# A fused decoder layer: the order of work within a batch's turn

### Which function is being tuned?

```python
x = x + attention(layernorm(x))          # 4 batches, 512 x 512; 16 heads, 4 key groups, causal
x = x + ssm(ctx, layernorm(x))           # selective scan over the context, gated by silu(layernorm(x))
x = x + mlp(layernorm(x))                # mxfp4 weights, 512 -> 2048 -> 512, gelu

# ssm, for one batch: 512 channels, 512 positions, 16 states
u = silu(conv1d(in_proj(ctx)) + conv_b)
dt_low, Bm, Cm = split(x_proj(u))
dt = softplus(dt_proj(dt_low) + dt_b)
state = state * exp(dt * A) + (dt * u) * Bm      # the scan over positions, one row for each of 16 states
y = sum_over_states(state * Cm) + D * u
y = y * silu(z)
```

### What was edited?

- The turn runs from `n = -12` to `UNITS + 7` instead of `-4` to `UNITS + 15`.
- The scan preparation of the next batch is done directly behind the units, in two halves of the channels. The context projection goes to units 25 and 27.
- The output projection of a batch is done in the next turn, at `n = -12` to `-2`, in two groups of two tiles; seven half steps of the scan (feed, scan, ... feed) stand at `n = -9` to `-2`. The last batch's projection is done behind its turn. Gate and the addition of the scan to the stream go to `n = 2` to `7`.
- A row of C is no longer spread by TensorE and copied by ScalarE: the rows are stored once to DRAM, and each is loaded to all partitions by a DMA that ScalarE issues.
- `y` is copied by DMA to the stream buffer `xn` at the end of a turn, and the gate reads it there. The next stream is loaded to `xn` later.
- Steps 0 to 8 use three ring buffers, steps 9 to 15 two (`padded` is free for the context's projection then).
- The inverse row sums and head outputs of two units are handled in one operation each.

```diff
-FIRST, LAST = -4, UNITS + 15
-STEP_FIRST, STEP_LAST = -2, UNITS + 1
-STEP_AT = {STEP_FIRST + j * (STEP_LAST - STEP_FIRST) // (2 * NS - 1): divmod(j, 2) for j in range(2 * NS)}
-HALVES = [UNITS + k for k in (5, 6, 7, 9, 11, 13, 14, 15)]
-WO_TILES = ((0, 1), (2,), (3,))
+FIRST, LAST = -12, UNITS + 7
+EARLY = (-9, -8, -7, -6, -5, -4, -2)
+STEP_LAST = UNITS - 1
+LATE = 2 * NS - len(EARLY)
+STEP_AT = {n: divmod(j, 2) for j, n in enumerate(EARLY)}
+STEP_AT.update({j * STEP_LAST // (LATE - 1): divmod(len(EARLY) + j, 2) for j in range(LATE)})
+HALVES = (-12, -11, -10, -9, -8, -6, -4, -2)
+WO_TILES = ((0, 1), (2, 3))
+RING_OF = [s % 3 if s < 9 else (s - 9) % 2 for s in range(NS)]
+INP_AT = (UNITS - 7, UNITS - 5)
...
+                def park(i):
...
+                    sp.wait_ge(*summed(i, 16 * NS))
+                    sp.sem_inc(issued, 1)
+                    sp.dma_start(parked, y[:, :, :]).then_inc(y_parked.sem, 16)
...
                         if s >= 0 and not scanning:
                             if s == 0:
                                 pe.wait_ge(*bc_ready(i, 1))
-                            pe.wait_ge(*(c_copied(i, s) if s else c_copied.before(i, NS)))
+                            else:
+                                pe.wait_ge(*fed(i, s))
                             spread(s).then_inc(b_spread.sem, 1)
+                            if n < 0:
+                                front(i, n, first)
+                        if n in HALVES and not first:
+                            half_tile(i - 1, HALVES.index(n), False)
...
-                        if scanning:
-                            pe.wait_ge(*fed(i, s + 1))
-                            spread(NS + s).then_inc(c_spread.sem, 1)
...
+                    if n == UNITS + 3:
+                        if not in_turn(i):
+                            pe.wait_ge(w_loaded[1], NW[1])
                         x_proj(i, b)
-                    if n in (UNITS + 10, UNITS + 12):
-                        dt_proj(i, b, (n - UNITS - 10) // 2)
+                    if n == UNITS + 4:
+                        compress(i, b, 0)
+                    if n in (UNITS + 5, UNITS + 6):
+                        dt_proj(i, b, n - UNITS - 5)
+                    if n == UNITS + 7:
+                        compress(i, b, 1)
...
+                def load_row(i, s):
+                    if s == 0:
+                        act.wait_ge(*c_stored(i, 16))
+                        act.wait_ge(*bc_ready(i, 1))
                     if s >= 2:
                         act.wait_ge(*weighed(i, s - 1))
-                    copy(c_sb[:, s % 2, :], BC[:, :]).then_inc(c_copied.sem, 1)
+                    act.sem_inc(c_issued, 1)
+                    act.dma_start(c_sb[:, s % 2, :], c_dram[s].partition_broadcast(P)).then_inc(c_loaded[s % 2].sem, 16)
...
-                    if s >= 3:
-                        dve.wait_ge(*summed(i, 16 * (s - 2)))
-                    V.tensor_tensor(by_rows(ring[s % 3]), du[:, :, :], BC[:, :].unsqueeze(1).broadcast_to([P, NI, S]), ALU.mult)\
+                    users = [t for t in range(s) if RING_OF[t] == RING_OF[s]]
+                    if users:
+                        dve.wait_ge(*summed(i, 16 * (users[-1] + 1)))
+                    V.tensor_tensor(by_rows(ring[RING_OF[s]]), du[:, :, :], BC[:, :].unsqueeze(1).broadcast_to([P, NI, S]), ALU.mult)\
                         .then_inc(fed.sem, 1)
```

More of the change, by code:

```diff
@@ L412, in free, with yt_bank @@
                 eng.wait_ge(*sig(i, count, turns if at >= 0 else turns - 1))
+            def yt_bank(t, alone):
+                return TR[:, t % 2, :] if alone else tr_bank("yt", t)
+            absent = set()
             def sc_free(eng, i, kind, n):
-                free(eng, i, sc_uses, sc_place[kind, n] - 2)
+                side = sc_side[sc_place[kind, n]]
+                at = sc_place[kind, n] - 1
+                while sc_side[at] != side or at >= 0 and sc_uses[at][0] in absent:
+                    at -= 1
+                free(eng, i, sc_uses, at)
             def unit(n):
@@ L445, in tr_free @@
             def tr_free(eng, i, kind, n):
-                at = tr_place[kind, n]
-                free(eng, i, tr_uses, at - 2 if at >= 2 else max(k for k in range(len(tr_uses)) if k % 2 == at) - len(tr_uses))
+                at = tr_place[kind, n] - 2
+                while at >= 0 and tr_uses[at][0] in absent:
+                    at -= 2
+                free(eng, i, tr_uses, at if at >= 0 else max(k for k in range(len(tr_uses)) if k % 2 == at % 2) - len(tr_uses))
             block = outer.enter_context(nc.Block())
@@ L493, in store, with turn @@
                     sp.dma_start(x2_t[b], xs[:, :, :]).then_inc(x2_stored.sem, 16)
-                def turn(i, after, first, last):
+                def turn(i, following, after, first, last):
                     for g in range(KV):
@@ L504, in turn @@
                               .then_inc(qr_moved.sem, 16)
-                        if g == 0 and not first:
+                        if g == 1 and not first:
+                            sp.wait_ge(*gated(i - 1, 1))
+                            sp.sem_inc(issued, 1)
+                        if g == 1 and first:
+                            sp.wait_ge(*xt_done(0, ND))
+                        if g == 1 and not last:
+                            sp.dma_start(xn[:, :, :], x_t[following]).then_inc(xn_loaded.sem, 16)
+                        if g == 1 and last:
+                            quant_load(sp, 0, w_blocks[:, 0:CH])
+                        if g == 1 and not first:
                             store(i - 1)
@@ L580, in transpose_probs, with spread_inverse @@
                         last.then_inc(pt_done.sem, 1)
[L582 to L588, removed]
+                def spread_inverse(i, p):
+                    pe.wait_ge(*inv_ready(i, p + 1))
+                    tr_free(pe, i, "inv", p)
+                    for a in range(2):
+                        for e in range(2):
+                            last = mm(tr_bank("inv", p)[VD * e:VD * (e + 1), a * P:(a + 1) * P],
+                                      rinv[:, p % 2, 2 * a + e:2 * a + e + 1].broadcast_to([P, VD]), ident[:, :], start=True, stop=True)
                     last.then_inc(inv_spread.sem, 1)
@@ L777, in turn @@
                             next_batch(i, n, i + 1)
[L778 to L783 removed]
+                for n in range(LAST + 1):
                     next_batch(-1, n, 0)
@@ L788, in _ @@
                 turn(B - 1, False, True)
-                pe.wait_ge(*inv_copied(B - 1, UNITS))
+                for h in range(2 * NT):
+                    half_tile(B - 1, h, True)
+                pe.wait_ge(*inv_copied(B - 1, TWOS))
                 for c in (0, 1):
@@ new lines, in next_batch @@
+                    if n == UNITS + 2:
+                        if in_turn(i):
+                            act.wait_ge(*av_done(i, UNITS))
+                        for h in range(2):
+                            act.wait_ge(*conv_step(b, 3 * (h + 1)))
+                            nc.scalar.activation(u[:, 2 * h:2 * h + 2, :], conv[:, 2 * h:2 * h + 2, :], ACT.Tanh).then_inc(tanh_ready.sem, 1)
+                            for c in (2 * h, 2 * h + 1):
+                                act.wait_ge(*xt_done(b, c + 1))
+                                copy(xnT[:, c, :], tr_bank("xt", c)).then_inc(xt_evac.sem, 1)
@@ L909, in next_batch @@
+                    if n == UNITS + 7:
+                        for h in range(2):
+                            act.wait_ge(*onep_ready(b, h + 1))
+                            nc.scalar.activation(logp[:, 2 * h:2 * h + 2, :], onep[:, 2 * h:2 * h + 2, :], ACT.Ln).then_inc(logp_ready.sem, 1)
                         act.wait_ge(*cn_rstd(b, 2))
@@ L972, in turn @@
                             nope(i, 2 * (g + 1) + k // 2 - 1)
-                        if n == FIRST + 3:
-                            act.wait_ge(*u_ready(i, 1))
-                            act.wait_ge(*gated.before(i, 1))
+                        if n == EARLY[0]:
+                            act.wait_ge(*u_ready(i, 2))
+                            if not first:
+                                act.wait_ge(*y_parked(i - 1, 16))
                             for m in range(NI):
@@ L979, in turn @@
                             last.then_inc(y_ready.sem, 1)
+                        if n == 2 and not first:
+                            gate(i)
                         if not last_turn:
@@ L983, in turn @@
                             next_batch(i, n, i + 1)
+                for n in INP_AT:
+                    next_batch(-1, n, 0)
                 stream_norm(0)
@@ L1165, in second_zeros @@
-                def second_zeros(i):
-                    dve.wait_ge(*sp_step(i, 5))
-                    dve.wait_ge(*y_ready(i, 1))
-                    V.memset(dA[1][:, :, 0:1], 0.0).then_inc(scan_fed.sem, 1)
-                def compressed_norm(i, b):
-                    dve.wait_ge(*in_evac(b, 2))
```

(47 more changed lines are left out.)

495 lines of the change are left out of this document (245 added, 250 removed).

### Where does the old version spend its time?

The page is one execution under the profiler, slowest core; times in us unless marked ns, Lnnn a source line. Parts: engine busy times, 40 slices in busy tenths (PEclk is TensorE's granted clock), DMA queues, the critical chain, the costliest instruction groups (busy, mean ns, idle before and its releaser), DMA issues. The chain is left out here.

```text
span 1358.4 us, 16748 instructions
## 1 busy us (share of the span) xinstructions
PE 1080.8 (80%) x5469; PEld 584.1 (43%) x5490; DVE 1011.7 (74%) x1134; ACT 751.5 (55%) x1559; POOL 473.4 (35%) x187
## 2 busy tenths in 40 slices
PE   6479887987889789588888967888782168999997
PEld 3135444534445454344554434545431134444443
DVE  2598899567989956798896579788898699644434
ACT  3477777437768754666776366677502143444343
POOL 0034455202545530164554104444566244111010
PEclk9679999997999899798999987899995588999999
DMA  9025554401744450064445305445520510202020
GB/s 299 0 51 102 110 111 94 109 0 24 179 101 102 94 138 3 9 163 101 102 94 109 93 8 139 98 101 121 144 74 0 196 62 0 93 1 93 0 93 31
DMA packets 35248, 116.92 MB, mean 86 GB/s; under 512 B 6352, under 2 KB 7120, under 8 KB 25952
## 3 DMA queue, kind: packets, MB, share of 16 engines
q0 software_dynamic: 9216, 67.11, 24.8%
q1 hardware_dynamic: 25952, 48.80, 10.7%
HBM read 36.21 MB, written 8.39 MB: 33 GB/s over the span
## 5 line engine op out<-in xcount | busy, mean ns | idle before, releaser
L1307 POOL TENSOR_TENSOR ring<-ring,c_sb 128x2048 f32<-128x2048 f32 x44 | 199.3, 4530 | 311.3 <-DVE ring L1087 274.7
L1087 DVE TENSOR_TENSOR_SCAN ring<-dA,ring 128x2048 f32<-128x2048 f32 x44 | 194.9, 4430 | 29.8 <-ACT dA L836 29.8
L563 PE MATMUL SC<-k_sb,queries 128*128 128x512 f32 (+3 forms) x512 | 190.5, 483 | 26.2 <-ACT queries L802 15.9
L836 ACT ACTIVATE dA<-dt,A 128x511 f32<-128x511 f32 x256 | 170.4, 721 | 5.4 <-DVE dA L1168 5.4
L600 PE MATMUL AV<-probsT,v_sb 128*64 128x128 f32 x1280 | 106.5, 298 | 72.0 <-DVE heads_out L1069 69.3
L824 ACT ACTIVATE probs<-SC,nmax 128x128 f32<-128x128 f32 (+3 forms) x256 | 132.4, 525 | 48.7 <-DVE nmax L1056 48.1
L802 ACT ACTIVATE probsT<-TR 128x512 f32<-128x512 f32 (+1 forms) x192 | 101.8, 530 | 87.4 <-PE TR L578 86.5
L1056 DVE TENSOR_REDUCE nmax<-SC 128x2 f32<-128x256 f32 (+3 forms) x128 | 104.4, 816 | 35.0 <-PE SC L565 34.3
L1511 DVE SCALAR_TENSOR_TENSOR hlo<-hid,hscale,hhi 128x512 f16<-128x512 f32 x64 | 66.3, 1043 | 86.1 <-ACT hhi L1570 86.1
L563 PEld LDWEIGHTS SC<-k_sb,queries 128*128 128x128 f32 x512 | 90.6, 211 | 80.2 <-issue 48.5
L1307 POOL TENSOR_TENSOR padded<-padded,c_sb 128x2048 f32<-128x2048 f32 x20 | 90.7, 4533 | 79.5 <-DVE padded L1087 79.5
(11 more groups left out here) (195 smaller groups left out, 1977.9 us busy)
## 6 DMA issues: line engine op xcount, KB each, us to landing
y<-ring POOLq DMA_DIRECT2D x44, 1024.0 KB, 7.1
y<-padded POOLq DMA_DIRECT2D x20, 1024.0 KB, 7.5
xn<-in_x SPq DMA_DIRECT2D x5, 1024.0 KB, 5.1
zn<-x_scratch SPq DMA_DIRECT2D x5, 1024.0 KB, 7.3
xs<-in_x SPq DMA_DIRECT2D x4, 1024.0 KB, 10.6
queries<-rot SPq DMA_DIRECT2D x64, 64.0 KB, 2.8
x_scratch<-xs SPq DMA_DIRECT2D x4, 1024.0 KB, 5.1
chunk<-in_w_blocks SPq DMA_DIRECT2D x4, 1024.0 KB, 10.0
```

The costliest lines, as they stand in the source:

```text
L563: mm(o[:, e, 0:keys], q_sb[:, g % 2, 2 * a + e, qt * P:(qt + 1) * P], k_sb[:, g, 0:keys], start=True, stop=False)
L836: last = nc.scalar.activation(dA[s % 2][:, m, 1:S], dt[:, m, 1:S], ACT.Exp, scale=A[:, m, s:s + 1])
L1087: V.tensor_tensor_scan(r, dA[s % 2][:, :, :].rearrange("p m l -> p (m l)"), r, 0.0, ALU.mult, ALU.add)\
L1307: G.tensor_tensor(by_rows(ring[s % 3]), by_rows(ring[s % 3]), c_sb[:, s % 2, :].unsqueeze(1).broadcast_to([P, NI, S]), ALU.mult).then_inc( ...
```

### How long did it take before?

| | |
|---|---|
| median of 3 runs | 1359.32 us (1359.1 to 1359.84) |
| profiled execution, its own time | 1360.21 us |
| its span | 1358.4 us |
| TensorE busy | 1080.8 us, 80% |
| VectorE busy | 1011.7 us, 74% |
| ScalarE busy | 751.5 us, 55% |
| GpSimd busy | 473.4 us, 35% |
| mean granted TensorE clock | 0.905 of full speed |

### Did it help?

New time over old: 1.0356, so slower.

The kernel after takes 1407.91 us (median of 4 runs, 1406.3 to 1408.85), the kernel before took 1359.21 us beside it: a ratio of 1.0356, 95% interval 1.0331 to 1.0382. The change costs 48.7 us, where 23 us less was forecast. The profiled execution of after spans 1407.0 us, that of before 1358.4 us.

What follows compares the result with a forecast made beforehand. Attention stretches were taken as near the limits of VectorE (ahead) and TensorE, with junctions filled by TensorE's output projection while VectorE waits. Terms -36 - 12 + 23 + 2 = -23 us gave 1336 us, between 1308 and 1368.

Steps and rivals of the forecast that it cites:

- The attention units: Attention stretches of 172 to 176 us: VectorE and TensorE need about 140 us each, 165 us expected, 9 less, four times, 36.
- the 8 us that "come in": In each attention stretch: the gate, the adds of the scan and some statistics add 8 us to VectorE.
- the context projection, 7 us of TensorE: In the attention stretch: the first projection of the context, 7 us of TensorE, was already in it or beside it.
- The junctions: Between attention stretches: preparation some 36 us, 3.5 steps 23, adds 5, small work 6; 70 us instead of 74, three times, 12.
- The first turn: Ahead of the first turn's units: early steps with nothing beside them, 23 us more.
- The last turn's tail: End of the last turn: left as it is, with 2 us more for the projection put behind it.
- The way to the other side: From the tenth step two buffers remain; VectorE waits on late C rows or accumulations, 4 us lost per stretch: 1400 us.

### Why was the prediction wrong?

The forecast was 1336 us, 23 us less; the kernel took 1407.91 us, 48.7 us more.

**The main cause** is where operations stand in the engines' lists, and not how much work there is: VectorE's busy time fell from 1011.7 to 1008.0 us and TensorE's from 1080.8 to 1060.3, and the kernel took 48.7 us more. TensorE writes the values of a pair of units into one PSUM buffer and cannot write the next pair before VectorE has taken the head output from it. It cannot write new scores either before ScalarE has taken the exponentials of old ones. The change put long operations ahead of both. TensorE's waits for head outputs rose from 69.3 to 123.7 us, VectorE's for scores from 34.3 to 104.1 us. Three such operations have a number:

- The convolution, 12.1 us of VectorE, stands ahead of a head output in each gap between turns, which it did not before. With nothing changed but the convolution put behind that head output the kernel took 1394.46 us, 13.5 less. This is shown.
- The gate stands among the units. ScalarE's 4.8 us of it delay exponentials, VectorE's 4.5 us delay the first head output. In the three turns that have it the first 8 units took 45.4, 42.4 and 42.4 us. They took 35.3 in the first turn, which has no gate, and 35.7 to 35.9 in the kernel before, so this is 22.7 us in all. That is a comparison of turns: no run moved the gate alone, and the additions of the scan moved in the same stretch, from units 0 and 1 to 6 and 7.
- Scans of 4.4 us stand ahead of head outputs, 5 in each turn. With all scans among the units put behind a head output, and their feeds ahead, the kernel took 1386.98 us, 20.9 less. In a variant with nearly all steps among the units, moving them so (and one scan ahead of the units) took the time from 1466.37 to 1380.80 us. But the kernel before has such scans too, and TensorE waited as long behind them over the whole span (49.8 us, 49.7 after). So the 20.9 us are a gain that was left lying, and only in part the reason why the new kernel is slower: in the middle 16 units these waits rose from 22.1 to 39.6 us.

The runs with the scans and with the convolution put behind were not combined on the new kernel. If they add, it would take about 1373 us, still more than the 1359 before.

**The attention units (forecast: 9 us less in each of four turns).** This is the step that failed most. I added up that VectorE would need 140 us and TensorE 140, and set 165 us for a stretch as if its length followed from the busy sums. From the first to the last unit the four turns took 22.2 us more instead of 36 less, 58 of the 72 us by which the forecast missed. VectorE's busy time did fall, by 12.9 us in the second turn, and the stretch grew by 10.9. Three terms were wrong. First, steps taken out of the units are worth much less than their time: leaving 17.8 us of steps out of the kernel before shortened a stretch by 6.9 us, a price of 0.39. In the new kernel the middle 16 units have two scans and a feed less, 11.1 us, and gave back only 2.0 to 2.6 us a turn. Second, the gate was counted only as VectorE work, in the 8 us that "come in"; the 4.8 us of ScalarE and the delay of the first head output were not in the sum, and the first 8 units grew by 9.5, 6.5 and 6.7 us in turns 2 to 4. (The additions of the scan, also in those 8 us, were among the units before.) Third, I had written that the context projection, 7 us of TensorE, was in the stretch or beside it already, and left it out: in turns 1 to 3, which have it, the last 8 units took 3.2 to 3.6 us more, and in the fourth, which has none, 1.1 less.

**The junctions (forecast: 4 us less in each of three).** They took 3.2 us more each. The idea behind it held in part: the scan preparation, from the last unit to its last product, fell from 74.1 to 56.7 us. But from there to the first unit it is 41.0 us instead of 20.5, for 3.5 steps instead of one. The output projection beside them hid part of that: with 20.1 us of early steps left out a gap became about 8 us shorter, so a step costs 0.39 to 0.44 of its time here, about what it costs among the units. By these prices, moving steps from one place to the other could gain next to nothing. The term that the forecast lacks is the convolution's stall in front of the head output: without it the gaps were 3.6 to 5.4 us shorter, 93.1 us on average against 94.6 in the kernel before.

**The first turn (forecast: 23 us more).** Right in size: its first unit starts 22.9 us later (108.4 instead of 85.4). The forecast took this for 23 us of VectorE work with nothing beside it, and that is only part of it: with 20.1 us of the early feeds and scans left out the first unit came 7.5 us earlier, and with only one half step ahead of the units 15.0 us earlier. What holds the rest was not separated.

**The last turn's tail (forecast: 2 us more).** It was 6.1 us less, from the last unit to the end; the cause stays open.

**The way to the other side that I named** was two buffers and late C rows or accumulations, with VectorE waiting behind them. The time was near its 1400 us, but not by that way: the feeds wait 13.7 us for accumulations in the whole span, 1.3 to 3.6 us at a time, and with ScalarE's decays put ahead of the C rows' loads the time was 1409.92 us, no better. In pairs of units handled one by one again, the kernel took 1428.10 us; the gate had to be moved for it, so how much the pairing adds to the stalls by itself stays open. No run gave the values a second buffer.

**Contention.** Where the convolution or a scan of VectorE started during a multiplication of GpSimd it was longer by about the rest of it: the convolution by 3.8 us in each gap (12.08 instead of 8.29), one early scan by 2.2 us in each turn (6.62 instead of 4.42). The convolution before stood clear of it, and 15 of its 64 scans were held by 0.1 to 1.2 us. What this costs of the 48.7 us no run shows. By the Trainium skill, page "SBUF — State Buffer", section "Who interferes with whom", a VectorE instruction with two SBUF inputs contends with a GpSimd instruction that reads SBUF, and the later one is fully blocked; by that rule the trace agrees, to about 0.1 us.

### What carries over to other kernels?

When two in-order engines hand a single buffer back and forth, put the short operation that frees it ahead of the long independent ones; here that order was worth 13.5 us (one convolution a gap), 20.9 us (the scans among the units) and 85.6 us (the scans of a variant with nearly all of them there). Follow an operation that is moved on every engine that takes part in it: the gate's ScalarE half, left out of the sum, came ahead of exponentials. The length of a stretch does not follow from the larger busy sum, here 91% for VectorE and 84% for TensorE: find the price of an operation by leaving a few out, in the place it leaves and in the place it goes to. And a turn that overlaps across iterations pays for its first one in full, here 22.9 us.

### What did the runs show of the hardware?

A VectorE scan of 128 x 2048 floats took 4.4 us alone, 6.6 us when it began 2.3 us before the end of a 4.5 us GpSimd multiplication, and, in the kernel before, 4.9 us when 0.65 us of such a multiplication were left: it is held until that ends, not slowed in proportion. A row of C broadcast from DRAM to 128 partitions, 256 KB, landed 3.6 us (median) after its issue, and GpSimd's idle time ahead of its weighings was put down to the scans (370.8 of 371.1 us), not to the row. The mean granted clock of TensorE was 0.905 of full speed before, 0.887 after and 0.867 in the 1466 us run. The query projection's matmuls (96 rows, 512 columns) went from a median of 592 to 670 ns, and the longest took 1169 ns, nearly twice 592, near the length that the lower of the two levels, 1.2 GHz, gives them. By the Trainium skill, page "TensorE: Matmul & The Clock Gate", Part 1, activity is what releases the throttle. These three clocks fall as TensorE's waits grow, which agrees with it, but the run with the scans behind the head outputs had 0.879 with shorter waits than the kernel after (102.6 instead of 123.7 us for head outputs), so waits alone do not order them.
